# A fused Mamba, attention and expert kernel: one convolution tile moved off TensorE, shorter output transposes, bf16 ranks, 39 expert slots and later first weight loads

### Which function is being tuned?

```python
# Mamba: projection, causal convolution of width 4 over time per channel, SiLU, scan, gate
z, xBC, dt = jnp.split(X @ W_in.T, [D_INNER, D_INNER + CONV_DIM], axis=-1)       # 256 | 256 + 2*64 | 4
xBC = silu(conv(xBC) + conv_b)                                                   # D_CONV = 4 taps
x, Bm, Cm = jnp.split(xBC, [D_INNER, D_INNER + D_STATE], axis=-1)
h = h * dA_t + dBx_t;  y_t = einsum('bhpn,bn->bhp', h, C_t)                      # 4 heads, 64 states
y = rms_norm((y + D * x) * silu(z)) * norm_w
x = layernorm(x + (y @ W_out.T + x))
# attention
x = x + softmax(q @ k.T / sqrt(8)) @ v @ w_proj                                  # of layernorm(x)
# experts: each token goes to the expert with the largest logit
one_hot = jax.nn.one_hot(argmax(xf @ gate_w + gate_b), 8)
out = one_hot-weighted sum over experts of gelu(xf @ w1[e]) @ w2[e]
x = layernorm(x + (x + out))
```

### What does the change do?

- The second x tile (`TAPPED = 1`) is projected by one matmul. ScalarE copies the projection, writes its last tap with the bias, and makes the three other products; GpSimd adds each, shifted; ScalarE applies the SiLU.
- In VectorE's list `carry` stands ahead of `other_parts`. The early scores are shared out differently: fewer before the last gate, more behind.
- The output transposes of attention are plain fp32 matmuls against 36 columns of the identity for each 128 rows, in place of 128 columns.
- The operands of the ranking matmuls are bf16.
- 39 slots in place of 40; the slots past the loop's last full turn are unrolled.
- SyncE loads the weights of slot 0 alone before it waits for the scattered rows (before: of slots 0, 2, 4, 6); ScalarE those of slot 1 alone (before: 1, 3, 5, 7).

```diff
-NSLOT = NT + E
+NSLOT = NT + E - 1
+TAPPED = 1
...
             def project_x(b, r, p):
...
-                for q in range(Q):
-                    conv_tile(b, q, q)
+                conv_tile(b, 0, 0)
+                pe.matmul(bank_a[TAPPED][:], w_in[:, NX + TAPPED * P:NX + (TAPPED + 1) * P], xt[:, bass.ds(b * T, T)],
+                          start=True, stop=True).then_inc(in_proj, 1)
 
             def project_z(b, r, p):
                 for q in range(Q):
-                    pe.wait_ge(conv_silu, 3 * b + 1 + q)
+                    if q == TAPPED:
+                        pe.wait_ge(x_first, 2 * b + 2)
+                    else:
+                        pe.wait_ge(conv_silu, 3 * b + 1)
...
             def take_x(b, r, p):
...
-                for q in range(Q):
-                    act.wait_ge(in_proj, 5 * b + 1 + q)
-                    act.activation(x_conv[:, p, q], bank_a[q][:], ACT.Silu, bias=conv_b[:, q:q + 1]).then_inc(conv_silu, 1)
+                act.wait_ge(in_proj, 5 * b + 1)
+                act.activation(x_conv[:, p, 0], bank_a[0][:], ACT.Silu, bias=conv_b[:, 0:1]).then_inc(conv_silu, 1)
+                act.wait_ge(in_proj, 5 * b + 2)
+                act.wait_ge(x_prod, (KC - 1) * b)
+                act.copy(x_raw[:], bank_a[TAPPED][:]).then_inc(x_first, 1)
+                act.activation(x_conv[:, p, TAPPED], bank_a[TAPPED][:], ACT.Identity, bias=conv_b[:, TAPPED:TAPPED + 1],
+                               scale=x_tap[:, TAPPED, KC - 1:KC]).then_inc(x_first, 1)
+
+            def products(b, r, p, first, last):
+                for n in range(first, last):
+                    k = KC - 2 - n
+                    act.wait_ge(x_first, 2 * b + 1)
+                    if n == 2 or after(b, 1):
+                        act.wait_ge(x_sum, (KC - 1) * b + n - 1 if n == 2 else (KC - 1) * b)
+                    act.activation(x_part[:, n % 2], x_raw[:], ACT.Copy, scale=x_tap[:, TAPPED, k:k + 1]).then_inc(x_prod, 1)
+
+            def two_products(b, r, p):
+                products(b, r, p, 0, 2)
+
+            def third_product(b, r, p):
+                products(b, r, p, 2, 3)
+
+            def tapped_x(b, r, p):
+                act.wait_ge(x_sum, (KC - 1) * (b + 1))
+                act.activation(x_conv[:, p, TAPPED], x_conv[:, p, TAPPED], ACT.Silu).then_inc(conv_silu, 1)
...
-            batches(act, ("end", early_loads), (0, take_x), (0, take_z), (2, normed), (0, first_tap), (2, affine), (0, take_bc),
+            batches(act, ("end", early_loads), (0, take_x), (0, take_z), (0, two_products), (2, normed), (0, first_tap),
+                    (2, affine), (0, third_product), (0, tapped_x), (0, take_bc),
                     (2, kept), (2, first_parts), (1, squares), (2, second_parts), ("end", row_copy))
...
             batches(v, (0, taps), ("end", maxima_0), (1, gate), (0, weigh), (2, rests), ("end", maxima_6), (0, scans01),
-                    (1, mean_square), ("end", maxima_8), (0, scan2), (0, scan3), (1, add_x), (0, weigh_seg), (2, other_parts),
-                    ("end", maxima_9), (0, carry))
+                    (1, mean_square), ("end", maxima_8), (0, scan2), (0, scan3), (1, add_x), (0, weigh_seg), (0, carry),
+                    (2, other_parts), ("end", maxima_9))
...
+            def x_taps(b, r, p):
+                pool.wait_ge(x_first, 2 * b + 2)
+                for n in range(KC - 1):
+                    pool.wait_ge(x_prod, (KC - 1) * b + n + 1)
+                    if n:
+                        pool.wait_ge(x_sum, (KC - 1) * b + n)
+                    pool.tensor_tensor(x_conv[:, p, TAPPED, n + 1:T], x_part[:, n % 2, 0:T - n - 1], x_conv[:, p, TAPPED, n + 1:T],
+                                       ALU.add).then_inc(x_sum, 1)
...
-            batches(pool, (2, root_ms), (1, to_chunk_end), (2, root_var), (1, add_squares), (0, carry_c), ("end", split_max))
+            batches(pool, (2, root_ms), (1, to_chunk_end), (2, root_var), (0, x_taps), (1, add_squares), (0, carry_c), ("end", split_max))
...
                 pe.wait_ge(ot_done, NG * b + g + 1)
                 for j in range(J):
-                    mm = pe.transpose(misc[:, j * P:(j + 1) * P], o_t[:, j * P:(j + 1) * P], ident[:, 0:P])
+                    mm = pe.matmul(misc[:, j * HG * (DK + 1):(j + 1) * HG * (DK + 1)].rearrange("p (i c) -> p i c", i=HG),
+                                   o_t[:, j * P:(j + 1) * P],
+                                   ident[:, 0:P].rearrange("p (i x) -> p i x", i=HG)[:, :, 0:DK + 1], start=True, stop=True)
                 mm.then_inc(ot_tr, 1)
...
-                pe.matmul(misc[:, 0:J * E], route["tri_less"][:], one_hot[:].rearrange("p e j -> p j e"), start=True, stop=False)
+                pe.matmul(misc[:, 0:J * E], tri_bf[:], one_hot[:].rearrange("p e j -> p j e"), start=True, stop=False)
...
         sp.wait_ge(counted, 11)
-        for k in range(0, U, 2):
-            load_w1(k)
+        load_w1(0)
         sp.wait_ge(counted, 12)
         sp.wait_ge(zero_in, 16 * (1 + E))
         sp.wait_ge(rows_out, 16 * J * B)
...
-            if k >= U and k % 2 == 0:
+            if k and k % 2 == 0:
                 load_w1(k)
...
         for k in range(1, U, 2):
+            if k == 3:
+                act.wait_ge(zero_in, 16 * (1 + E))
+                act.wait_ge(rows_out, 16 * J * B)
```

More of the change, by code:

```diff
@@ L58, in mamba_phase @@
         bc_acc = sb("bc_acc", [P, T])
+        x_tap = sb("x_tap", [P, Q, KC])
+        x_raw = sb("x_raw", [P, T])
+        x_part = sb("x_part", [P, 2, T])
         conv_b = sb("conv_b", [P, Q + 1])
@@ L132, in mamba_phase @@
         bc_sum = sem("bc_sum")
+        x_sum = sem("x_sum")
+        x_prod = sem("x_prod")
         sq_sum = sem("sq_sum")
         z_done = sem("z_done")
+        x_first = sem("x_first")
         conv_silu = sem("conv_silu")
@@ L237, in _ @@
                 (bc_tap[:], d["bc_tap"]),
+                (x_tap[:].rearrange("p q k -> p (q k)"), d["x_tap"]),
                 (conv_b[:], d["conv_b"]),
@@ L362, in behind_turn @@
             def behind_turn(n):
-                early_scores(*((1, 2), (14, 17))[n])
+                early_scores(*((1, 2), (12, 15))[n])
             def behind_qkv(n):
                 if n == 0:
-                    early_scores(6, 7)
+                    early_scores(2, 3)
                 else:
@@ L374, in behind_qkv @@
                     mm.then_inc(mx_tr, 1)
-                    early_scores(20, N_EARLY)
+                    early_scores(18, N_EARLY)
             def behind_out(n):
                 if n == 0:
-                    early_scores(9, 14)
+                    early_scores(5, 12)
             def project_x(b, r, p):
@@ L444, in outputs @@
                     for c in range(J):
-                        if isinstance(b, int) and b == B - 1 and q == 0:
-                            early_scores(2 + c, 3 + c)
                         for k in range(2):
@@ L465, in project_out @@
                 if isinstance(b, int) and b == B - 1:
-                    early_scores(7, 9)
+                    early_scores(3, 5)
                 pe.wait_ge(sq_sum, b + 1)
@@ L487, in project_qkv @@
                 if isinstance(b, int) and b == B - 1:
-                    early_scores(17, 19)
+                    early_scores(15, 17)
                 pe.wait_ge(z_done, 2 * up_to(b + 3))
@@ L491, in project_qkv @@
                     if isinstance(b, int) and b == B - 1 and n == 1:
-                        early_scores(19, 20)
+                        early_scores(17, 18)
                     if n == 1:
@@ L745, in maxima_0 @@
                 if n == 0:
-                    early_maxima(0, 6)
+                    early_maxima(0, 2)
             def maxima_6(n):
                 if n == 0:
-                    early_maxima(6, 8)
+                    early_maxima(2, 4)
             def maxima_8(n):
                 if n == 0:
-                    early_maxima(8, 9)
+                    early_maxima(4, 5)
             def maxima_9(n):
-                early_maxima(*((9, 20), (20, N_EARLY))[n])
+                early_maxima(*((5, 18), (18, N_EARLY))[n])
             batches(v, (0, taps), ("end", maxima_0), (1, gate), (0, weigh), (2, rests), ("end", maxima_6), (0, scans01),
-                    (1, mean_square), ("end", maxima_8), (0, scan2), (0, scan3), (1, add_x), (0, weigh_seg), (2, other_parts),
-                    ("end", maxima_9), (0, carry))
+                    (1, mean_square), ("end", maxima_8), (0, scan2), (0, scan3), (1, add_x), (0, weigh_seg), (0, carry),
+                    (2, other_parts), ("end", maxima_9))
         @block.gpsimd
@@ L868, in attention_phase @@
         first_one = sb("first_one", [P, J])
-        one_hot = sb("one_hot", [P, E, J])
+        one_hot = sb("one_hot", [P, E, J], BF16)
         go_on = sb("go_on", [P, E, J])
-        so_far = sb("so_far", [P, E, J])
-        ones_sq = sb("ones_sq", [P, P])
+        so_far = sb("so_far", [P, E, J], BF16)
```

(16 more changed lines are left out.)

### Where does the old version spend its time?

How to read it: one execution, slowest core, us unless ns; L and a number is a source line. 1 busy time by engine, 2 the same in 40 slices (tenths; PEclk the granted TensorE clock), 3 DMA queues, 4 the chain that set the end, 5 groups by cost and what they waited for, 6 DMA issues and landing times.

```text
span 851.2 us, 16435 instructions
## 1 busy us (share of the span) xinstructions
PE 757.1 (89%) x4489; PEld 378.7 (44%) x4490; DVE 597.2 (70%) x1212; ACT 474.3 (56%) x862; POOL 220.8 (26%) x329
## 2 busy tenths in 40 slices
PE   6699999999876799999999999999999997249992
PEld 6245654556534123333333333333333432249992
DVE  1376777888766678888887888868888861416772
ACT  1311454443513478777776877768777776125550
POOL 0024332444212200202203112122031221306674
PEclk9986999999956699999999999999999999569997
DMA  5232244334531432122221213222131430177760
GB/s 167 97 96 86 63 149 129 120 96 148 180 96 62 115 83 65 31 73 63 67 62 56 72 37 91 52 64 62 41 96 32 123 87 26 54 186 218 245 212 28
DMA packets 52637, 81.52 MB, mean 96 GB/s; under 512 B 10632, under 2 KB 32520, under 8 KB 51560
## 3 DMA queue, kind: packets, MB, share of 16 engines
q1 hardware_dynamic: 45880, 67.14, 27.8%
q10 hardware_dynamic: 3888, 6.95, 2.7%
q0 software_dynamic: 2816, 6.84, 2.4%
HBM read 57.28 MB, written 19.55 MB: 90 GB/s over the span
## 4 chain that ended last, share of the span: by engine, by line
PE 56%; DVE 4%; issue 2%; DMA 2%; ACT 1%; POOL 1%; POOLq 0%; SPq 0%; ACTq 0%; DVEq 0%
PE pv_ps L1070 14%; PE t_ps L1059 14%; PE s_ps L1050 12%; PE s_ps L1599 4%; PE t_ps L1609 4%; DVE neg_max L1254 2%; PE misc L1086 2%; PE misc L1098 1%; DMA scratch_rows<-row_cur,dest 1%; PE misc L1078 1%; PE misc L1110 1%; ACT p_t L1195 1%; PE s_ps L1591 1%; PE misc L1092 0%; PE misc L1104 0%
## 5 line engine op out<-in xcount | busy, mean ns | idle before, releaser
L1195 ACT ACTIVATE p_t<-t_ps 128x512 f32<-128x512 f32 x512 | 294.6, 595 | 105.0 <-PE t_ps L1059 88.3
L1254 DVE TENSOR_REDUCE neg_max<-s_ps 128x2 f32<-128x1024 f32 x244 | 293.1, 1222 | 70.8 <-PE s_ps L1050 68.2
L1059 PE MATMUL t_ps<-q_st,k_st 84*128 84x512 bf16 x512 | 197.3, 388 | 6.2 <-ACT p_t L1195 4.1
L1050 PE MATMUL s_ps<-k_st,q_st 72*128 72x512 bf16 x488 | 149.4, 388 | 3.3 <-PEq L39 1.9
L1070 PE MATMUL pv_ps<-p_t,v_st 128*32 128x512 f32 x1024 | 139.0, 615 | 1.3 <-ACT p_t L1195 1.0
L1059 PEld LDWEIGHTS t_ps<-q_st,k_st 84*128 84x128 bf16 x512 | 50.0, 99 | 172.1 <-ACT p_t L1195 136.6
L1420 POOL TENSOR_TENSOR max_part<-neg_max,zero 128x16 bf16<-128x16 f32 x31 | 7.6, 244 | 303.9 <-DVE neg_max L1254 303.9
L1050 PEld LDWEIGHTS s_ps<-k_st,q_st 72*128 72x128 bf16 x488 | 46.3, 99 | 38.1 <-DVE neg_max L1254 8.6
L339 PE MATMUL bank_a<-xt,w_tap 128*128 (+4 forms) x128 | 61.9, 640 | 0.0
L521 ACT ACTIVATE x_conv<-bank_a,conv_b 128x512 f32<-128x512 f32 x16 | 11.0, 687 | 76.1 <-PE bank_a L339 76.1
L649 DVE TENSOR_TENSOR_SCAN seg<-decay_bc,ident 128x512 f32<-128x512 f32 x32 | 46.5, 1497 | 0.0
(11 more groups left out here) (195 smaller groups left out, 1034.5 us busy)
## 6 DMA issues: line engine op xcount, KB each, us to landing
q_st<-scratch_q SPq DMA_DIRECT2D x90, 96.0 KB
k_st<-scratch_k SPq DMA_DIRECT2D x90, 96.0 KB
decay_bc<-scratch_decay SPq DMA_DIRECT2D x8, 1024.0 KB, 5.4
q_st<-scratch_rows SPq DMA_DIRECT2D x40, 128.5 KB, 2.5
scratch_q<-part SPq DMA_DIRECT2D x40, 128.0 KB, 1.7
k_st<-in_w ACTq DMA_DIRECT2D x20, 256.0 KB, 2.8
k_st<-in_w SPq DMA_DIRECT2D x20, 256.0 KB, 3.2
cum_bc<-scratch_cum SPq DMA_DIRECT2D x16, 256.0 KB, 6.5
```

The source lines that it names most:

```text
L1050: mm = pe.matmul(s_ps[u][:, j % 2], q_st[p][g][0:KS, i, j * P:(j + 1) * P], k_st[p][g][0:KS, i], start=True, stop=True)
L1059: pe.matmul(t_ps[i % 2][:], k_st[p][g][0:KM, i, m * P:(m + 1) * P], q_st[p][g][0:KM, i], start=True, stop=True).then_inc(st_mm, 1)
L1195: act.activation(p_t[:, (HG * m + i) % NPT], t_ps[i % 2][:], ACT.Exp, scale=SCALE).then_inc(exp_done, 1)
L1254: v.tensor_reduce(neg_max[:, g % 2, 2 * u:2 * u + 2, i], s_ps[u][:], AX_X, ALU.max, negate=True).then_inc(s_max, 1)
```

### How long did it take before?

| what | value |
|---|---|
| device time, median of 3 runs | 853.57 us (853.05 to 854.81) |
| the profiled execution: its time | 853.0 us |
| the profiled execution: span of the trace | 851.2 us |
| TensorE busy (share of the span) | 757.1 us (89%) |
| VectorE busy | 597.2 us (70%) |
| ScalarE busy | 474.3 us (56%) |
| GpSimd busy | 220.8 us (26%) |
| mean granted TensorE clock | 0.923 |
| chain of waits: share of TensorE | 56% |

### What was predicted before the run?

TensorE was taken as the limit in the Mamba steps and attention, with VectorE next in the Mamba steps; -9.5 - 1 + 11 - 5 - 3 - 2 = about -9 gave 844.5 us, range 833 to 857.

### Faster or slower?

Change in run time: +1.4%.

The kernel after takes 865.55 us (median of 4 runs, 862.49 to 868.89) against 854.19 us before in the same measurement: 1.0135 of it, 95% interval 1.0113 to 1.0156. On another chip, measured again with 12 runs, it took 861.57 us against 854.85 (1.0078, interval 1.0054 to 1.0103). It is slower both times.

A forecast was written before the change was run, and what follows sets the result against it.

The forecast's parts named there:

- the short transposes in attention: Attention, TensorE the limit: two records of at least 0.12 us replace one of 0.15; 11 us lost.
- the Mamba stage: Mamba steps: three convolution matmuls fewer on TensorE, 1.2 us a step won until VectorE binds, 9 to 10 us.
- The rival: Mamba step, from a follow-up run: the ScalarE and GpSimd chain delays it by itself, 866 to 874 us; no chance given.
- The two products that the forecast feared: Mamba step: the normed tiles that TensorE turns wait behind two more products; no separate size given.
- The strongest way to the other side: Mamba steps: chain stalls TensorE, nothing won; attention loses 11 us, first slots' weights late; about 858 us; slower 0.18.
- bf16 ranks: Attention: bf16 halves six records a step of about 0.19 us; some 5 us back.
- Later first weights: End of attention: the scatter's 8.16 us flight shares queues with eight weight loads; six of them later, 3 us off.
- The fortieth slot: Expert slots: one slot fewer saves TensorE 0.89 us up, as much down and a transpose; 1.9 us.
- The maxima moved behind the last gate: Mamba stage: moving the maxima behind the last gate wins 1 us more.

The follow-up runs named there:

- the gap filled: Two idle fp32 matmuls, results unused, put ahead of the turn of the normed tiles in the kernel after: 852.9 us, 0.999 of before.

### Why was the prediction wrong?

The forecast was 844.5 us, faster, with 833 to 857 as its range; the kernel took 865.55 us, and 861.57 on another chip, against 854.2 and 854.9 before.

**The main cause of the slower time is the short transposes in attention.** With them alone put back to full ones the kernel took 847.25 us, 0.9905 of before; with the whole Mamba part (the convolution tile moved off TensorE, the order of the lists, the early scores) taken out instead it stayed at 860.93 us against 861.57. In the profiles attention is 10.8 us longer with the short form (435.0 us against 424.2). By the ratios to before the short form costs some 15 us (0.9905 against 1.0078); the 4 us more than attention shows are within the width of the two intervals, and weren't traced. The forecast had this step right in kind and size (11 us): TensorE works 98% of that stage; a transpose is one record of 0.15 us, while a plain fp32 matmul is two of 0.12 us even with few columns, each with a weight load of its own. The weight loads of the two forms in the page of after and in the groups of before:

```profile
L1129 PEld LDWEIGHTS misc<-ident,o_t 128*128 128x128 f32 x256 | 34.3, 196 | 6.2 <-issue 1.9
```

```profile
L1086 PEld LDWEIGHTS misc<-ident,o_t 128*128 128x128 f32 x120 | 15.1, 141 | 6.0 <-issue 0.5
```

256 loads of 196 ns for 128 short transposes, where a long one had a single load of 141 ns. Ninety-two columns fewer to stream didn't pay for that: the plain fp32 records take 0.12 us with 8 or 36 columns and 0.13 with 128. That the weight loads set this pace fits their sum (29.4 us of loads beside 27.4 of matmuls for the short transposes between 300 and 700 us), but wasn't tested apart.

**The step that failed is the Mamba stage: 9.5 us was to be won by relieving TensorE, and about nothing was won.** The forecast took TensorE, busy 29.07 of 30 us, for the limit, and let it win until VectorE's busy time would bind. It missed two things and priced a third too low.

- One step of the pipeline (one batch row) was already a ring of waits through all engines, 25.9 us long: the RMS norm's mean square and its power on VectorE and GpSimd, the layer norm's sums on VectorE and its power on GpSimd, the normed tiles on ScalarE, their transposes and the outputs on TensorE, the scans on VectorE, and again. On it the convolution lay for 0.9 us only. With three of the eight convolution matmuls simply left out of the kernel before, and no work put elsewhere, the full-clock steps took 25.3 and 25.5 us, and TensorE's wait for the normed tiles rose from 2.6 us to 11.2 over six steps. That is 0.4 to 0.6 us a step where 1.2 was forecast. The forecast also read the step as some 20 us from a count of matmul records; the mean squares in the timeline are 25.9 us apart. A window of 60 us can hold the convolutions of three steps without holding three whole steps. And it priced a convolution record at 0.48 us, a mean with half-clock stretches in it, where one at full clock takes 0.44: without the three matmuls TensorE's work in such a step fell by 2.4 us (25.2 to 22.84), not 2.9. A busy share says nothing of slack: two limits of nearly the same length stood side by side.
- A TensorE that waits can lose clock. In after it waited 12.3 us for the normed tiles over six steps, up to 2.9 at once, and its granted clock went to 0.5 (1.2 GHz) for some stretches; two of the steps then took 31.8 and 34.9 us. With the matmuls left out the kernel before got slower, 861.34 us against 855.77, at a granted clock of 0.87 for 0.94 between 60 and 240 us. With 1.4 us a step of useless matmuls ahead of that wait, after came down to 852.9 us, at 0.96. The Trainium skill, TensorE: Matmul & The Clock Gate, section "HAM oscillation — how this bites in real kernels", describes a kernel whose waits send the clock back to half rate over and over; these runs show the same in some of the steps, not in all.
- The new chain over ScalarE and GpSimd costs more than its own instructions. It makes C (of the reference's B and C) late, and GpSimd, busy with a product of C, begins the RMS norm's power 1.10 us behind the mean square in place of 0.21. That puts 0.9 us back on the ring in two of the six steps of after, and there TensorE's wait is 2.8 to 2.9 us in place of 1.66.

The rival, that the new chain (three additions of 1167 ns on average and five more ScalarE passes) delays the step by itself, isn't enough alone: without any chain the kernel was slow too, at 861.34 us. But it isn't refuted either. With the gap filled and a granted clock of 1.00 in all six steps, the five behind the first took 132.1 us against 129.4 before, so the step wasn't shorter even at full clock. How the loss divides between the chain and the clock wasn't measured, as no run took the chain's delay away alone. The two products that the forecast feared ahead of the normed tiles cost little (the tiles began 0.13 us behind their last input at 169.81 us), and so did the stall ahead of the second z tile (up to 0.4 us).

How much the Mamba part costs depends on the execution. The same code took 285.4, 292.2 and 299.8 us to the first exponential; by medians on one chip it cost 0.6 us, which is nothing beyond the scatter. Against the 289.3 us of before that is 3.9 us less, 2.9 more and 10.5 more, so the 10.5 us of the first profile can't be put down to the edit as they stand. What decides which steps run at half clock wasn't found.

**The strongest way to the other side was named rightly, and its price too low.** It said that nothing is won in the Mamba stage while attention loses, 858 us. The runs were 861.6 and 865.6 us, since a stalled TensorE can lose clock as well and since the expert stage gave less than forecast. The stall that it blamed on the chain is there in part, but without any chain the kernel was slow too. The chance of slower, 0.18, was too small for a gain that rested on a busy share.

**The smaller steps.**

- bf16 ranks, 5 us back: 3.9 us (attention of 424.2 us against 428.1 with long transposes in both). The 128 x 128 weights load in 98 ns in bf16 against 190 to 192 ns in fp32. The Trainium skill, TensorE: Matmul & The Clock Gate, section "Weight-path perf modes — Fast Weight Load (FWL) and DoubleRow", names a faster load that fp32 weights don't get, and the trace agrees.
- Later first weights, 3 us: 1.1 us by the two profiles, some 2.5 over all. From the last exponential to the first transpose of a slot it took 36.4 to 37.9 us in the five profiles with them, and 39.0 to 40.0 in the three without. The scatter's flight took 6.84 to 7.35 us with them and 8.16 to 9.08 without, so the six weight loads weren't the most of it.
- The fortieth slot, 1.9 us: 0.7 us by the two profiles, nothing over all (from the first transpose of a slot to the end 94.1 to 95.3 us with 39 slots, 94.4 to 94.8 with 40). TensorE works 0.11 + 0.89 + 0.89 us less, but the second slot's rows now come late: it waits twice for rows, 1.9 us more behind the first wait of 17.5, where before waited once.

```profile
PE s_ps L1636 <- DMA q_st<-scratch_rows: 19.4, 2, 17.5
```

```profile
PE s_ps L1591 <- DMA q_st<-scratch_rows: 18.4, 1, 18.4
```

That the later weights caused that second wait is likely by their order in the queue (weights and rows are issued in turns), but was not tested alone.

- The maxima moved behind the last gate, 1 us: from the seventh mean square to the first exponential it took 53.3 to 56.0 us in the four profiles with the new Mamba part, against 56.7 before and 56.8 with the old Mamba part put back. Right in size, as far as the clock's scatter lets one say.

### What carries over to other kernels?

Before moving work off an engine that is busy 97% of a software-pipelined step, follow one step round through the timeline and add up the ring; if it is as long as the busy time, the work removed turns into waiting, and on TensorE waiting can cost clock on top. Then look at what the work becomes elsewhere: here it delayed an input of an engine that was on the ring. A shape change that cuts streamed columns is worth nothing where the time of a matmul hardly depends on them (0.12 us a record at 8 columns, 0.13 at 128), and a transpose at one record beats a plain fp32 matmul at two. When one code gives 285 to 300 us for the same stage in several profiles, compare stages over several executions before a difference is put down to an edit.

### What did the runs show of the hardware that was not expected?

- Leaving out three of eight convolution matmuls a step (2.4 us) made a kernel slower (861.34 us against 855.77), and adding 1.4 us a step of useless ones to another made it faster (852.9 us, from 1.0078 to 1.0135 of before to 0.999).
- Waits of under 3 us, once a step of some 26 us, stood at a fall of the granted clock to 0.5, but not at each. In the six steps of after the wait was 2.87 and 2.82 us in two, and the clock fell in both; it was 1.66 us in four, and the clock fell in one. With waits of 0.44 us (before) or 0.3 to 1.4 us (gap filled) no fall followed in the six steps.
- Executions of one kernel lay 7 to 10 us apart: on one chip before took 851.92 to 858.62 us in 22 of them, after 858.2 to 867.31 in 12, and the change without its Mamba part 858.83 to 868.78 in 11.
